# Moving three weight loads of a transformer layer on eight cores: the output-projection weights, the first gate/up weights, and the gate/up weights at the chunk boundary

## The diff under test

The load of woTcat is issued in head 8, after that head's seven transpose steps, and no longer after the last step. The two guT buffers are allocated first in the feed-forward stage (over the place of attnT), and the first guT load is issued before the stage's barrier, once the last matmul of the projection is done. At the end of a chunk, the guT load for the first block of the next chunk is no longer issued one block ahead; it is issued at the start of that chunk, after the wait for the last reads of xlnT and ahead of the 16 transposing loads of xlnT.

```diff
--- before.py
+++ after.py
@@ -766,19 +766,19 @@
                     if h + 2 < NH:
                         nh_loaded.append(load_head(h + 2))
                     phaseT_step(7)
+                    if h == min(8, NH - 1):
+                        p.waits("sync", [ph_done_evt[k] for k in range(HC)])
+                        p.dma("sync",
+                              woTcat[:, :].rearrange("p (hc o) -> p hc o", o=H),
+                              woT_d.ap().rearrange("p (hc o) -> p hc o", o=H),
+                              inc=y_woT)
+                        n_woT = y_woT.n
                 flush_factor()
                 phaseT_step(len(tspec))
                 n_phT = [(c_ph[0], c_ph[0].n), (c_ph[1], c_ph[1].n)]
                 attn_t = t_mm.n
                 attn_v = v_ev.n
                 attn_s = s_ac.n
-                wo_ph = [ph_done_evt[k] for k in range(HC)]
-                p.waits("sync", wo_ph)
-                p.dma("sync",
-                      woTcat[:, :].rearrange("p (hc o) -> p hc o", o=H),
-                      woT_d.ap().rearrange("p (hc o) -> p hc o", o=H),
-                      inc=y_woT)
-                n_woT = y_woT.n
 
             p.scope = "p3_wo_ln1"
             with ExitStack() as st3:
@@ -846,6 +846,7 @@
                     stg3b_free[sp] = (c_x[sp], cs2)
                     stg3f_free[sp] = (c_x[sp], cs2)
                 n_xln = [(c_x[0], c_x[0].n), (c_x[1], c_x[1].n)]
+                p3_end_mm = t_mm.n
 
         p.scope = "p4_ffn"
         p4_barrier = ([(t_mm, t_mm.n), (v_ev, v_ev.n), (s_ac, s_ac.n)]
@@ -853,12 +854,12 @@
         ITB = IB // 128
         with ExitStack() as st4:
             e4 = st4.enter_context
+            guT = [e4(nc.sbuf_tensor(f"guT{pp}", [128, HC * 2 * IB], BF16))
+                   for pp in range(2)]
             acc = [e4(nc.sbuf_tensor(f"acc{i}", [128, H], F32))
                    for i in range(TCK // 128)]
             hsb = [[e4(nc.sbuf_tensor(f"h{pp}_{it}", [128, TCK], BF16))
                     for it in range(ITB)] for pp in range(2)]
-            guT = [e4(nc.sbuf_tensor(f"guT{pp}", [128, HC * 2 * IB], BF16))
-                   for pp in range(2)]
             wdT = e4(nc.sbuf_tensor("wdT", [128, ITB * H], BF16))
             gact = [e4(nc.sbuf_tensor(f"gact{i}", [128, 512], F32))
                     for i in range(2)]
@@ -880,9 +881,11 @@
             guT_r = [guT[pp].ap()[:, :].rearrange(
                 "p (hc r o) -> p hc r o", r=2, o=IB) for pp in range(2)]
 
-            def load_gu(gb):
+            def load_gu(gb, extra=None):
                 par = gb % 2
                 ws = list(n_phT)
+                if extra:
+                    ws += extra
                 if guT_free[par] is not None:
                     ws.append(guT_free[par])
                 return p.dma("sync", guT_r[par],
@@ -966,6 +969,7 @@
                         acc_free[st2] = (v_ev, cv)
                 hsb_free[par] = (t_mm, t_mm.n)
 
+            pre_gu0 = load_gu(0, extra=[(t_mm, p3_end_mm)])
             ngu = []
             for chk in range(NCH):
                 r0 = chk * TCK
@@ -973,10 +977,10 @@
                 if chk == 0:
                     p.waits("sync", p4_barrier)
                     p.waits("scalar", p4_barrier)
-                    ngu.append(load_gu(gb0))
                 else:
                     p.wait("sync", t_mm, xlnT_free[1])
                     p.wait("scalar", t_mm, xlnT_free[1])
+                ngu.append(pre_gu0 if chk == 0 else load_gu(gb0))
                 for hc in range(HC):
                     p.dma("sync", xlnT[hc][:, :],
                           xln_bf.ap()[hc, r0:r0 + TCK, :],
@@ -993,7 +997,7 @@
                 nwds = {gb0: nwd0}
                 for ib in range(NB):
                     gb = gb0 + ib
-                    if gb + 1 < NCH * NB:
+                    if ib + 1 < NB:
                         ngu.append(load_gu(gb + 1))
                     gate_up_block(gb, n_xlnT)
                     guT_free[gb % 2] = (t_mm, t_mm.n)
```

## What the kernel has to compute

```python
qkv = jnp.einsum('bsh,oh->bso', x, w_qkv)         # -> q, k, v, 16 heads of 128
scores = jnp.einsum('bhqd,bhkd->bhqk', q, k) * scale
scores = jnp.where(causal, scores, jnp.finfo(scores.dtype).min)
attn = jnp.einsum('bhqk,bhkd->bhqd', jax.nn.softmax(scores, axis=-1), v)
x = _layernorm(x + jnp.einsum('bsh,oh->bso', attn, w_o))
gate, up = jnp.split(jnp.einsum('bsh,oh->bso', x, w_gate_up), 2, axis=-1)
x = _layernorm(x + jnp.einsum('bsi,hi->bsh', silu(gate) * up, w_down))
```

## Baseline

| what | value |
|---|---|
| median of 3 runs | 6810.08 us (6792.88 to 7117.52) |
| the profiled execution's own time | 6808.47 us |
| its span on the slowest core (core 0) | 6806.9 us |
| spans of the other cores | 6727.2 to 6765.2 us |
| TensorE matmul busy (core 0) | 5436.2 us, 80% of the span |
| VectorE / ScalarE busy | 1819.6 / 1077.9 us |
| guT load, 4096 KB, 32 times | 23.4 us from issue to landing (median) |
| wdT load, 2048 KB, 32 times | 7.4 us (median) |
| woTcat load, once (8 MB) | 26.7 us |
| xow load, 1024 KB, 16 times | 4.8 us (median) |
| wdT_d store of a transposed slab, 512 KB, 64 times | 5.5 us (median); last one issued at 3652.0 us |

### Its profile

One profiled execution on the slowest core, in us unless ns is written; L12 is line 12 of the kernel. 1 busy time (PEld: TensorE's weight loads), 2 busy tenths in 40 slices (PEclk: granted clock), 3 DMA queues, 4 the chain that ended last, 5 costly groups with the idle time before them and its releaser, 6 DMA issues.

```text
span 6806.9 us, 60551 instructions; the slowest of 8 cores (6727.2 to 6806.9 us)
## 1 busy us (share of the span) xinstructions
PE 5436.2 (80%) x22848; PEld 2222.2 (33%) x22848; DVE 1819.6 (27%) x2864; ACT 1077.9 (16%) x1318; POOL 126.4 (2%) x171
## 2 busy tenths in 40 slices
PE   4699626618978778887854879999999499999994
PEld 3344212203412111111211434444444244444442
DVE  3211100001123332333221413333333233333333
ACT  2100000000034444444421300000000200000002
POOL 0000000000000000000000000000000000000000
PEclk6899868759989898989976989999999799999997
DMA  9999999994232766766566552222222522222211
GB/s 198 156 130 134 128 123 128 128 121 84 50 89 77 179 165 164 182 172 143 130 167 200 174 160 75 75 75 75 79 84 79 155 74 81 83 81 78 75 50 62
DMA packets 994634, 793.60 MB, mean 117 GB/s; under 512 B 773938, under 2 KB 922546, under 8 KB 967602
## 3 DMA queue, kind: packets, MB, share of 16 engines
q1 hardware_dynamic: 786370, 462.55, 28.3%
q0 software_dynamic: 146032, 243.28, 21.9%
q10 hardware_dynamic: 61952, 83.90, 4.0%
HBM read 588.32 MB, written 327.16 MB: 134 GB/s over the span
## 4 chain that ended last, share of the span: by engine, by line
PE 66%; SPq 16%; DMA 10%; DVE 4%; ACT 2%; issue 2%; DVEq 0%; ACTq 0%; POOLq 0%
PE ps L124 36%; PE psW L124 29%; SPq L187 16%; DVE frow_f L175 3%; DMA stg_ph<-wd_bf 3%; DMA xan<-xa 2%; DMA wdT_d<-stg_ph 2%; DMA out<-ostg 1%; ACT prT L139 1%; ACT ostg L139 1%; DMA wsl<-wqkv_cb 1%; PE ps L440 0%; DVE prT L164 0%; PE psW L440 0%; DMA woTcat<-woT_d 0%
## 5 line engine op out<-in xcount | busy, mean ns | idle before, releaser
L139 ACT ACTIVATE prT<-psW,cvecs 128x1024 bf16<-128x1024 f32 x640 | 712.5, 1113 | 2573.5 <-PE psW L124 2573.5
L124 PE MATMUL psW<-xlnT,guT 128*128 128x512 bf16 x4096 | 909.5, 380 | 151.1 <-ACT gact L139 85.2
L124 PE MATMUL ps<-xlnT,guT 128*128 128x512 bf16 x4096 | 904.9, 379 | 0.0
L124 PEld LDWEIGHTS psW<-xlnT,guT 128*128 128x128 bf16 x4096 | 401.7, 98 | 638.4 <-issue 158.1
L124 PE MATMUL ps<-wsl,xT 128*128 128x512 bf16 x1024 | 247.2, 406 | 426.3 <-DMA wsl<-wqkv_cb 390.2
L124 PE MATMUL ps<-prT,ones128s 128*1 128x512 bf16 x1280 | 520.8, 407 | 70.1 <-DVE prT L164 70.1
L124 PEld LDWEIGHTS ps<-xlnT,guT 128*128 128x128 bf16 x4096 | 400.9, 98 | 483.2
L124 PE MATMUL ps<-prT,Vh 128*128 128x512 bf16 x1280 | 536.0, 419 | 0.0
L124 PE MATMUL psW<-Qh,Kh 128*128 128x512 bf16 x1280 | 417.0, 409 | 146.8 <-ACT prT L139 89.1
L124 PE MATMUL psW<-wdT,h 128*128 128x512 bf16 x2048 | 487.2, 381 | 15.3 <-DMA wdT<-wdT_d 15.3
L124 PE MATMUL ps<-wdT,h 128*128 128x512 bf16 x2048 | 484.0, 379 | 0.0
(11 more groups left out here) (56 smaller groups left out, 2524.6 us busy)
## 6 DMA issues: line engine op xcount, KB each, us to landing
guT<-wguT_d SPq DMA_DIRECT2D x32, 4096.0 KB, 23.4
wgu_bf<-wgu POOLq DMA_DIRECT2D x8, 8192.0 KB, 219.1
wguT_d<-stg_ph POOLq DMA_DIRECT2D x64, 1024.0 KB, 8.1
wdT<-wdT_d SPq DMA_DIRECT2D x32, 2048.0 KB, 7.4
xan<-xa SPq DMA_DIRECT2D x32, 1024.0 KB, 11.5
wd_bf<-wd POOLq DMA_DIRECT2D x2, 16384.0 KB, 245.6
wdT_d<-stg_ph POOLq DMA_DIRECT2D x64, 512.0 KB, 5.5
wqkv_cb<-wqkv POOLq DMA_DIRECT2D x12, 2048.0 KB, 39.9
```

What stands on the lines that cost most here:

```text
L124: e.matmul(o, l, r, start=st, stop=sp),
L139: lambda e, o=out, i=in_, f=func, kw=kw: e.activation(o, i, f, **kw),
```

## Forecast, written ahead of the run

The prediction took TensorE to be idle in three places where the change acts, each with another limit. Its terms, 39 + 14 - 3 = 50 us saved, gave 6760 us, range 6735 to 6795 us.

## Timing with the edit

Change in run time: -0.69%.

The kernel after the change ran in 0.9931 of the time of the kernel before (95% interval 0.99 to 0.9961), about 0.7% less; 0.69% of 6810 us is 47 us, and the interval is 27 to 68 us. Its median over 31 runs is 7223.21 us and that of the kernel before over 32 runs 7310.84 us. Cores 0 to 3 of that execution had a clock of 0.794 to 0.796 and took 7271.8 to 7413.6 us.

A forecast was written before the change was run, and what follows sets the result against it.

The forecast's parts named there:

- The projection, predicted 39 us: Output projection after attention: TensorE resumes near 3663 us with 128 of 1024 matmuls done, ending near 3857, not 3896.2 us.
- The gap to the feed-forward, predicted 14 us: Between projection and feed-forward: guT load 15.6 us before the barrier covers all but about 8 us of a 22.68 us hold-up.
- The chunk boundary, predicted hidden behind ScalarE, with 3 us charged for wdT: Chunk boundary: matmuls end near 5347 us, TensorE idle until 5413 us anyway; 3 us charged for possibly delayed wdT.
- The rival, that the 8 MB load would delay the head loads and the chain of transposes by 27 us: Attention: full 27 us delay, boundary loses 23.4 us, projection gains nothing: 6860 us; no chance of its own given.
- the end of the slab chain: After attention: last transposed weight issued at 3652.0 us, landing about 3657.5 us, and VectorE's first eviction waits for it.

The follow-up runs named there:

- half the head start: Kernel before with the woTcat load moved into head 8, TensorE waiting for the last transposed-weight store after the projection's first row tile: 212.8 us from that store's issue to projection end.

## Review

### Where the prediction was right, and where it missed

The forecast was 50 us saved, 6760 against 6810 us, a ratio of 0.9927, and no change beyond 2%. The measured ratio was 0.9931 (0.99 to 0.9961), about 47 us with an interval of 27 to 68 us. The main cause of the gain is the move of the 8 MB woTcat load away from the end of attention. With it the stretch from the issue of the last transposed slab's store to the end of the projection fell from 246.6 to 204.5 us, 42 of the 47 us, and with that move alone it took 205.3 and 205.6 us on two chips.

**The predicted median, 6760 us in a range of 6735 to 6795 us, missed.** The step that failed is the base from which the 50 us were taken: the forecast took the kernel before as 6810 us, the median of three runs, one of which (7117.52 us) was already far off. Over 32 runs that kernel has a median of 7311 us, and the kernel after one of 7223 us over 31 runs. Nine of the 32 and eleven of the 31 runs took less than 6820 us, and the others 6922 us or more. The clock goes with it: in one execution after the change, four cores with a mean granted clock of 0.794 to 0.796 took 7272 to 7414 us and the other four, at 0.903 to 0.907, 6686 to 6731 us. Both kernels have both kinds of run, so the change is not behind it; what lowers the clock in a run stays open. At the higher clock the change moved the time by about the forecast amount.

**That the sum came so close is in part luck.** The projection gave 3 us more than forecast and the gap to the feed-forward some 6 us less, and the two nearly cancel.

**The projection, predicted 39 us: right, measured 42 us.** The step was that the load no longer ends the wait, that TensorE computes eight PSUM banks during it, and that VectorE's first eviction still waits for the last slab and for xow. The trace after has 896 of 1024 matmuls left at the restart, and the restart stands behind the load of xow, the residual rows that VectorE adds, of 5.08 us. With the load moved but TensorE held until the last slab had been stored, the stretch took 226.7 us; on the same chip it took 247.4 us with the load at the end and 205.3 us with the load moved and TensorE free. So the absent load and the head start are worth about 21 us each. With half the head start it took 212.8 us. The PSUM page of the Trainium skill ("PSUM — Partial Sum Buffer", Specifications (TRN2)) has eight banks of 512 float32 values per partition; the 128 early matmuls, 16 for each output of 512 columns, agree with that.

**The gap to the feed-forward, predicted 14 us: mis-sized, measured 7.0 to 8.4 us.** The step was that a guT load issued 15.6 us before the barrier takes all but about 8 us off the time for which the first transpose is held up behind that load. It took off all of it: 16.74 us before and 1.17 us after on core 5. But the forecast kept the barrier in place, and it moved: it waits for the last layer-norm store, which took 5.05 us alone and 16.24 us beside the load. On core 5 that store is thus 11.2 us longer, the issue of the transposes is 43.98 - 21.63 = 22.4 us shorter, and the last landing is 2.9 us longer: 8.3 us saved. With this part of the change alone the gap fell by 7.0 us and the store took 13.5 to 20.9 us. The store goes out on ScalarE's queue and the load on the sync queue; the Trainium skill, page "DMA: Bandwidth & Descriptors", section Issuing engines are not separate DMA queues, has transfers of different issuing engines interleave on the same 16 DMA engines, and these store times agree.

**The chunk boundary, predicted hidden behind ScalarE, with 3 us charged for wdT: right in size, but not by way of wdT.** TensorE got a new wait of 14.3 to 24.0 us for xlnT, and its wait on ScalarE, which works through the layer norm of eight row tiles first, fell from between 81.6 and 85.2 us to between 58.0 and 69.7 us. With this part alone the feed-forward took 2699.0 us against 2695.7 us, ratio 0.9999. The wdT load hardly changed (8.43 against 7.19 us on core 5, 8.3 against 8.2 us on the mean of eight cores with this part alone). What came through, up to 12 us on a core, is seen in two other places. On core 5 after the whole change, the seven output stores of the layer norm that ScalarE waits for took 63.5 us together against 54.3 us, the first of them 12.83 against 8.78 us. With this part alone, two cores waited 5.4 and 4.7 us for the guT load of the next block. Why these transfers were slower was not isolated, and the length of the transposes ahead of them does not sort the cores: issuing them took 49 us on a core that lost 9 us, and 53 us on one that lost 1 us.

**The rival, that the 8 MB load would delay the head loads and the chain of transposes by 27 us: not borne out for the heads.** After its issue in head 8 the sync queue of core 5 still waited 25 us before it could load the next head, and attention ended at 3524.8 us against 3528.2 us before. Whether the chain of transposes is delayed stays open, as the next paragraph says.

**What stays open.** The forecast took the end of the slab chain, the transposing loads and stores of the last weights, as fixed. The store of the last slab is issued 54 to 132 us after attention, whichever kernel, and in six of the seven executions read for this, the slowest core is the one where it comes last. On cores 4 to 7, the four that can be read in both traces, it came 63.3 us after attention before the change and 84.8 us after it, while attention ended 12.7 us earlier: the last slab was 8.9 us later. Other runs don't repeat it: on one chip the mean was 95.1 us with the load move alone against 92.9 and 96.5 us without it, and 69.6 us with the load moved and TensorE held; on another chip it was 97.3 us with the move and 85.6 us with the move and half the head start. Whether the change shifts it by some microseconds can't be told from that spread.

### What to carry to other kernels

When a load is taken off the end of a wait, ask what the engine that starts earlier will run into next: here TensorE could start at once, but only until its eight banks were full, and the restart hung on the evicting engine's own input. A transfer started early is not free if the barrier it runs ahead of waits for another transfer: count the longer landing of that one against the time covered. A prefetch can be given up where an in-order engine has longer work queued at the same place; check that engine's wait on every core, and whether the load after it still lands in time. And a forecast in microseconds needs a base from as many runs as the result: here three runs gave 6810 us and 32 runs 7311 us.

### What the runs showed of the hardware that was not expected

The last 1 MB layer-norm store before the feed-forward took 4.96 to 6.42 us on all 48 cores of the six executions in which the 4 MB guT load comes after it, and 13.4 to 20.9 us on all 16 cores of the two in which the load runs beside it on another queue. At the chunk boundary the issue of the 16 transposing loads took 25.9 to 32.1 us without a guT load in front of it (before the change, with only the first guT load early, and with only the woTcat load moved) and 44.0 to 59.4 us with one (after the change, and with only this load moved). The sync queue of core 5 there, before:

```profile
5194.38 27.81 SPq L187 DMA_TRANSPOSE xlnT<-xln_bf  x16
```

and after:

```profile
5154.12 0.53 SPq L187 DMA_DIRECT2D guT<-wguT_d  x1
5154.70 59.14 SPq L187 DMA_TRANSPOSE xlnT<-xln_bf  x16
```

That is 31.3 us more, where the load takes 23.4 us from issue to landing by the median. Cores of one execution, with the same work, had the end of their transposing chain up to 75 us apart, counted from the end of their attention (54.3 to 129.5 us before the change).
